# Last layer with down products and pattern scores in rounded parts, low parts on GpSimd, and a new mixing order

**Profiler page.** How to read it: one execution, slowest core, us unless ns; L and a number is a source line. 1 busy time by engine, 2 the same in 40 slices (tenths; PEclk the granted TensorE clock), 3 DMA queues, 4 the chain that set the end, 5 groups by cost and what they waited for, 6 DMA issues and landing times. The chain is left out here.

```text
span 2166.5 us, 35048 instructions
## 1 busy us (share of the span) xinstructions
PE 1986.0 (92%) x11857; PEld 1199.3 (55%) x11874; DVE 1539.7 (71%) x3465; ACT 1036.7 (48%) x2246; POOL 514.4 (24%) x932
## 2 busy tenths in 40 slices
PE   6869999999999999999889999994778999999998
PEld 3433233333333333333289999993646777777776
DVE  7879888777887878778154333323659999999983
ACT  3436667666666667667744444432331222221112
POOL 4663123322222222222223333335500000000000
PEclk9989999999999999999999999997779999999998
DMA  6555011111101111110123222214420000000005
GB/s 200 186 165 221 30 43 52 57 42 39 40 26 35 40 43 43 43 43 11 49 79 117 89 87 86 88 42 144 144 68 1 20 20 20 21 20 20 10 10 160
DMA packets 111780, 143.69 MB, mean 66 GB/s; under 512 B 12152, under 2 KB 96768, under 8 KB 111232
## 3 DMA queue, kind: packets, MB, share of 16 engines
q1 hardware_dynamic: 87248, 98.09, 14.2%
q0 software_dynamic: 10400, 31.47, 4.3%
q10 hardware_dynamic: 13968, 12.06, 1.7%
HBM read 85.10 MB, written 56.10 MB: 65 GB/s over the span
## 5 line engine op out<-in xcount | busy, mean ns | idle before, releaser
L854 ACT ACTIVATE at_wt<-at_B 128x512 f32<-128x512 f32 (+3 forms) x1280 | 607.5, 538 | 278.3 <-PE at_B L953 265.3
L1259 DVE TENSOR_REDUCE at_piece_max<-at_A 128x1 f32<-128x512 f32 x768 | 488.6, 683 | 77.2 <-PE at_A L934 67.9
L971 PE MATMUL at_O<-at_wt,at_v 128*32 128x512 f32 (+3 forms) x2560 | 320.0, 552 | 0.0
L754 POOL TENSOR_SCALAR_AFFINE_SELECT at_wt<-at_wt 128x128 f32<-128x128 f32 x512 | 147.8, 294 | 653.2 <-ACT at_wt L854 644.4
L1256 DVE CUSTOM_DVE_ANT_0 at_junk<-at_A,s_hide 128x128 bf16<-128x128 f32 (+3 forms) x512 | 230.7, 487 | 80.4 <-PE at_A L934 80.0
L1474 PE MATMUL ex_H<-ex_xT,ex_w_in 128*128 128x256 f32 x1920 | 247.3, 285 | 4.0 <-DVE ex_xT L1581 4.0
L1474 PEld LDWEIGHTS ex_H<-ex_xT,ex_w_in 128*128 128x128 f32 x1920 | 236.5, 192 | 4.4 <-DVE ex_w_out L1586 4.4
L1595 DVE TENSOR_TENSOR ex_h<-ex_act_a,ex_H 128x256 f32<-128x256 f32 x160 | 66.8, 417 | 212.4 <-ACT ex_act_a L1523 212.3
L2160 ACT ACTIVATE l_act_g<-l_G 128x512 f32<-128x512 f32 x80 | 47.9, 599 | 300.4 <-PE l_G L2074 241.9
L934 PE MATMUL at_A<-s_k,s_q 96*128 96x512 bf16 (+2 forms) x480 | 164.9, 361 | 26.0 <-PEq L104 9.6
L1516 POOL TENSOR_TENSOR ex_hT<-ex_h,ex_hT 128x256 fp32r<-128x256 f32 x160 | 123.1, 774 | 253.7 <-ACT ex_hT L1527 253.7
(11 more groups left out here) (271 smaller groups left out, 2797.6 us busy)
## 6 DMA issues: line engine op xcount, KB each, us to landing
buf<-at_room POOLq DMA_DIRECT2D x10, 1024.0 KB, 8.7
s_first_rows<-buf SPq DMA_DIRECT2D x40, 256.0 KB, 2.7
expert_out<-ex_y ACTq DMA_DIRECT2D x40, 256.0 KB, 2.2
s_raw_in<-in_W_in SPq DMA_DIRECT2D x8, 1024.0 KB
q_parts<-parts SPq DMA_DIRECT2D x16, 384.0 KB, 3.5
s_down<-in_x SPq DMA_DIRECT2D x8, 512.0 KB, 4.7
xn<-s_raw_in SPq DMA_DIRECT2D x8, 512.0 KB, 5.5
at_v<-v SPq DMA_DIRECT2D x16, 256.0 KB, 3.2
```

What stands on the lines that cost most here:

```text
L754: pool.affine_select(block_, block_, [[1, P]], ALU.is_ge, 0.0, base=0, channel_multiplier=-1).then_inc(hidden, 1)
L854: act.activation(wt[(HP * p + h) % NE_][:, q0:CH], pB_of(p, h, u)[:, q0:CH], ACT.Exp, scale=D ** -0.5).then_inc(wt_ready, 1)
L971: pe.matmul(pO[j % 2][rows, q0:CH], vs[n % 3][:, kt // TPC, kt % TPC, :], wt[(HP * p + h) % NE_][:, q0:CH], start=kt < 2 and not late, sto ...
L1259: ins = dve.tensor_reduce(top, pA[slot % NA][:, 0:w], AX.X, ALU.max)
```

**Old kernel.**

| what | value |
|---|---|
| device time, median of 3 (lowest to highest) | 2156.44 us (2156.32 to 2161.35) |
| the profiled execution: time / span | 2168.27 / 2166.5 us |
| busy, share of the span: TensorE, VectorE, ScalarE, GpSimd | 92%, 71%, 48%, 24% |
| `mixing`, about 1490 to 1598 us: gathering operations of GpSimd | 64 of 0.95 us |
| last layer's sorting operations, 128x1024 | 240 of 1.22 us |
| last layer: scan / low part of x / gate times up, VectorE | 8 of 4.42 / 8 of 1.22 / 80 of 0.68 us |
| `finish`, about 2115 us to the end | ends with a transfer |

**Reference program.**

```python
# attention over 32 fixed patterns, 16 heads of 16; sparsemax in place of softmax
scores = einsum('blhe,bshe->bhls', x @ Wq + bq, patterns @ Wk + bk) / sqrt(16)
z_sorted = -sort(-scores); cum = cumsum(z_sorted)
support = 1 + k * z_sorted > cum                  # k = 1..32
tau = (cum[k_sup - 1] - 1) / k_sup                # k_sup = number in support
out = einsum('bhls,bshd->blhd', max(scores - tau, 0), values) @ Wo + bo
# experts: all 8 on every token, two chosen by score, and a shared one of twice the width
for e in range(8):
    y = (silu(x @ gate[e].T) * (x @ up[e].T)) @ down[e].T
    out += where(token chose e, y * mean share of e, 0)
out += shared_mlp(x)
```

**Change tried.**

- The down weights and the folded score weights go to DRAM as fp32 (`down_raw`, `scores_raw`) when they are made, and come back in `mixing`, where ScalarE rounds them to an fp32r high part and VectorE makes the low part by subtraction, one block of 256 or 512 columns a step from step 3 on.
- In `layer1` scores and down products are three fp32r terms (high x high, high x low, low x high). ScalarE makes the high part of h; GpSimd makes the low parts of h, of the score columns and of x (the last was VectorE's).
- An expert's mean share is multiplied into h by VectorE, in the operation that multiplies gate and up; the scaling of the down weights goes.
- The sort stops one stage earlier: the last stage's pairs are handled by a sum, a minimum, a scan over 1,024 pairs and a subtraction.
- `mixing`: TensorE transposes for the next step ahead, logits come one step later, and ScalarE copies the columns before it normalizes.
- One `sumy` buffer in place of two; half of `mixed` lies in the memory of the normalized rows; the gather loop of `finish` is unrolled on VectorE.

```diff
 # mixing
+            sp.dma_start(scores_raw[:], d["scores_raw"]).then_inc(raw_in, 16)
+            sp.dma_start(down_raw[:], d["down_raw"]).then_inc(raw_in, 16)
...
             pe.wait_ge(consts_in, 32)
-            for t in range(STEPS + 2):
+            turn(0)
+            for t in range(STEPS + 3):
                 if t < STEPS:
                     project(t)
-                if t >= 2:
+                if t + 1 < STEPS:
+                    turn(t + 1)
+                if 2 <= t < STEPS + 2:
                     route(t - 2)
-                    logits(t - 2)
+                if t >= 3:
+                    logits(t - 3)
...
+            turned(0)
             for t in range(STEPS + 2):
-                if t < STEPS:
-                    turned(t)
+                if t == FIRST:
+                    act.wait_ge(raw_in, 32)
+                if weights(0, t):
+                    act.copy(*weights(0, t))
+                if t + 1 < STEPS:
+                    turned(t + 1)
+                if t >= 2:
+                    columns(t - 2)
                 if 1 <= t <= STEPS:
                     normal(t - 1)
-                if t >= 2:
-                    columns(t - 2)
...
+                if weights(1, t):
+                    dve.wait_ge(aT_ready, t + 2)
+                    (low, raw), (high, _) = weights(1, t), weights(0, t)
+                    dve.tensor_tensor(low, raw, high.bitcast(F32), ALU.subtract)
 # layer1, TensorE
-                for k in range(EC):
-                    ins = pe.matmul(pZ[:], xT_score[:, k, t, :], s["to_scores"][:, k, :],
-                                    start=(k == 0), stop=(k == EC - 1))
+                steps = [(a, b, k) for a, b in TERMS for k in range(EC)]
+                for a, b, k in steps:
+                    ins = pe.matmul(pZ[:], xT_score[a][:, k, t, :], s[f"to_scores{b}"][:, k, :],
+                                    start=(a, b, k) == steps[0], stop=(a, b, k) == steps[-1])
...
-                pe.wait_ge(h_ready, MLPS * c + i + 1)
+                pe.wait_ge(h_high, MLPS * c + i + 1)
...
                 for t in range(TPC):
-                    ins = pe.matmul(pD[t // 2][:, t % 2, :], h[i % 2][:, t * P:(t + 1) * P], s["down"][:, ORDER[i], :],
-                                    start=False,
+                    for b in range(2):
+                        pe.matmul(pD[t // 2][:, t % 2, :], h_parts[i % 2][0][:, t * P:(t + 1) * P],
+                                  s[f"down{b}"][:, ORDER[i], :], start=False, stop=False)
+                pe.wait_ge(h_low, MLPS * c + i + 1)
+                for t in range(TPC):
+                    ins = pe.matmul(pD[t // 2][:, t % 2, :], h_parts[i % 2][1][:, t * P:(t + 1) * P],
+                                    s["down0"][:, ORDER[i], :], start=False,
                                     stop=(i == MLPS - 1 and t % 2 == 1))
 # layer1, ScalarE
+            def high_hidden(c, i):
+                act.wait_ge(h_ready, MLPS * c + i + 1)
+                act.copy(h_parts[i % 2][0][:], h[i % 2][:]).then_inc(h_high, 1)
...
+                    if i or c:
+                        high_hidden(c - (i == 0), (i - 1) % MLPS)
                     silu(c, i)
 # layer1, GpSimd
+            def score_lows(c, k):
+                pool.wait_ge(score_cols, COLS * c + k + 1)
+                pool.tensor_tensor(score_view(1, k), score_rows(c, k), score_view(0, k).bitcast(F32),
+                                   ALU.subtract).then_inc(score_low, 1)
+            def low(c):
...
+            def low_hidden(c, i):
+                pool.wait_ge(h_high, MLPS * c + i + 1)
+                pool.tensor_tensor(h_parts[i % 2][1][:], h[i % 2][:], h_parts[i % 2][0][:].bitcast(F32),
+                                   ALU.subtract).then_inc(h_low, 1)
+            for k in range(EC):
+                score_lows(0, k)
+            low(0)
+            for c in range(NCH):
+                for i in range(MLPS):
+                    low_hidden(c, i)
+                    if c + 1 < NCH and i < EC:
+                        score_lows(c + 1, i)
+                    if c + 1 < NCH and i == LOW:
+                        low(c + 1)
 # layer1, VectorE
                 if step == 0:
-                    dve.tensor_tensor_scan(run[:], seg[:], top[:], 0.0, ALU.mult, ALU.add).then_inc(sort_step, 1)
+                    dve.tensor_tensor(tops[:, :, 0], pairs[:, :, 0], pairs[:, :, 1], ALU.add).then_inc(sort_step, 1)
                 elif step == 1:
+                    dve.tensor_tensor(smaller, pairs[:, :, 0], pairs[:, :, 1], ALU.min).then_inc(sort_step, 1)
+                elif step == 2:
+                    dve.tensor_tensor_scan(tops[:, :, 1], seg[:], tops[:, :, 0], 0.0, ALU.mult,
+                                           ALU.add).then_inc(sort_step, 1)
+                elif step == 3:
+                    dve.tensor_tensor(tops[:, :, 0], tops[:, :, 1], smaller, ALU.subtract).then_inc(sort_step, 1)
+                elif step == 4:
...
-                wait(dve, down_made, n - 1)
-                dve.tensor_tensor(h[i % 2][:], act_g[i % 2][:], pU[i % 2][:], ALU.mult).then_inc(h_ready, 1)
+                if ORDER[i] >= NX:
+                    dve.tensor_tensor(h[i % 2][:], h[i % 2][:], pU[i % 2][:], ALU.mult).then_inc(h_ready, 1)
+                else:
+                    e = ORDER[i]
+                    dve.scalar_tensor_tensor(h[i % 2][:], h[i % 2][:], mean[:, e:e + 1], pU[i % 2][:], ALU.mult,
+                                             ALU.mult).then_inc(h_ready, 1)
```

More of the change, by code:

```diff
@@ L124, in latents @@
         sin = sb("sin", [P, S])
-        x = [s["down"][:, u * TPC:(u + 1) * TPC] for u in range(2)]
+        x = [sb(f"x{u}", [P, TPC, E])[:] for u in range(2)]
         stats = sb("stats", [P, TPC, 6])
@@ L535, in attention @@
         FAR = float(1 << 20)
+        down_raw = sb("down_raw", [P, NX + SI // I1, E])
+        scores_raw = sb("scores_raw", [P, EC, H * NPAT])
         def half(i):
@@ L707, in _ @@
                     max_store(n + 1, 0, PER_A * (n + 1) + M0_SLOT + 2)
+                if n == 0:
+                    sp.wait_ge(mlp_kept, KEPT * MLPS)
+                    sp.dma_start(d["down_raw"], down_raw[:]).then_inc(pats_in, 16)
+                    sp.wait_ge(act_step, at_act["to_scores1"])
+                    sp.dma_start(d["scores_raw"], scores_raw[:]).then_inc(pats_in, 16)
+            sp.wait_ge(pats_in, 48)
             assert HPAIRS % 3 == 1
@@ L883, in mlp_copy @@
                 act.wait_ge(turned, 2 * e + 2)
-                act.copy(s["down"][:, e], pD.rearrange("p k n -> p (k n)")).then_inc(mlp_kept, 1)
+                act.copy(down_raw[:, e], pD.rearrange("p k n -> p (k n)")).then_inc(mlp_kept, 1)
             act.wait_ge(pe_step, at_pe["pats"])
@@ L904, in _ @@
                 act.wait_ge(pe_step, at_pe[f"fold{k}"])
-                st.did(act.copy(columns(s["to_scores"][:, k], E), pQ))
+                st.did(act.copy(columns(scores_raw[:, k], E), pQ))
                 mlp_copy(4 + k)
@@ L1661, in mixing @@
         consts_in = sem("consts_in")
+        raw_in = sem("raw_in")
         x_in = [sem(f"x_in{u}") for u in range(NR)]
@@ L1677, in mixing @@
         SUMS, NORM = 5, 8
+        FIRST = 3
         x_rows = d["x"].rearrange("b (t w p) e -> (b t) p w e", p=P, w=2)
@@ L1684, in wait, with weights @@
                 eng.wait_ge(sm, v)
+        def weights(a, t):
+            i = t - FIRST
+            if 0 <= i < EC:
+                return s[f"to_scores{a}"][:, i], scores_raw[:, i]
+            if EC <= i < EC + NX + SI // I1:
+                return s[f"down{a}"][:, i - EC], down_raw[:, i - EC]
+            return None
         block = ctx.enter_context(nc.Block())
@@ L1720, in _, with turn @@
         def _(pe):
-            def project(t):
+            def turn(t):
                 u = t % 2
@@ L1728, in project @@
                 ins.then_inc(aT_made, 1)
+            def project(t):
+                u = t % 2
                 wait(pe, sums, SUMS * (t - 2) + 1)
@@ L1861, in _ @@
             dve.wait_ge(consts_in, 32)
-            for t in range(STEPS + 3):
+            BEHIND = 4
+            for t in range(STEPS + BEHIND):
                 if t < STEPS:
                     total(t, 0)
-                if t >= 3:
-                    choose(t - 3, 0)
+                if weights(1, t):
+                    dve.wait_ge(aT_ready, t + 2)
+                    (low, raw), (high, _) = weights(1, t), weights(0, t)
+                    dve.tensor_tensor(low, raw, high.bitcast(F32), ALU.subtract)
+                if t >= BEHIND:
+                    choose(t - BEHIND, 0)
                 if t < STEPS:
                     total(t, 1)
-                if t >= 3:
-                    choose(t - 3, 1)
+                if t >= BEHIND:
+                    choose(t - BEHIND, 1)
                 if t < STEPS:
                     total(t, 2)
-                if t >= 3:
-                    choose(t - 3, 2)
+                if t >= BEHIND:
```

(115 more changed lines are left out.)

23 lines of the change are left out of this document (10 added, 13 removed).

**Effect.** Slower: a run takes 4.6% more time than it did.

| | before | after |
|---|---|---|
| device time, median (lowest to highest) | 2156.38 us (2150.78 to 2168.04, 10 runs) | 2258.76 us (2251.18 to 2262.86, 10 runs) |
| ratio, 95% interval | | 1.0463 [1.0442, 1.0485] |
| the profiled execution: time / span | 2168.27 / 2166.5 us | 2256.21 / 2254.3 us |
| `mixing`, first gather to the last layer's first copy | 133.9 us | 125.8 us |
| last layer's start, to the first gate-and-up product | 20.8 us | 20.4 us |

The profiled execution of before also spent 7.0 us more ahead of `mixing`, in code that the change hardly touches, and is 12 us above the median. The whole loss is in the loop of the last layer, 102.2 us.

The account below looks back on a forecast made before the run. VectorE, held up by GpSimd's SBUF reads, was to bound the last layer's loop: 2156 + 72 (loop) + 4 (later start) - 10 (mixing), some 2222, less a little hidden waiting, so 2212 us, range 2112 to 2245.

Parts of the forecast that it names:

- this mechanism: Last layer's loop: each GpSimd low part holds up VectorE's two-SBUF-input sorts for most of its length, about 15 us a chunk.
- the length of a chunk: Last layer's loop: VectorE needs about 69 to 70 us a chunk and sets the end, 9 us a chunk more.
- some 10 us off: Last step of the sum: a little waiting hides under VectorE's idle time, taking some 2222 us to 2212.
- the 72 us that the sum had for the loop: Last layer's loop: 9 us a chunk more, 72 over eight chunks.
- TensorE's gain: Last layer's loop: three rounded terms save 31 us on down products, 17 on score products; TensorE falls to about 53 us a chunk.
- The way to the other side: Last layer's loop: GpSimd doesn't hold up sorts, both engines about 56 us a chunk, ending near 2110; faster had 0.28.
- The later start of the last layer: Last layer's start: some 4 us later, since its first products wait for GpSimd.
- The stage `mixing` with its new order: `mixing`: the new order gives back about 10 us, which the prediction couldn't size well.

**Why the prediction had the direction right and the time wrong.**

**Main cause.** The change made the kernel slower because GpSimd's subtractions read SBUF while VectorE sorts. With GpSimd clearing the same tiles in place of subtracting, the kernel took 2145.5 us against the change's 2258.8; with GpSimd subtractions that nothing waits for added to the kernel before, it took 2215.1 against 2161.8. In the last layer's loop VectorE was busy 541.2 us with the reads and 441.2 without: 100 us, or 12.5 for each of its eight chunks of 512 tokens. The prediction had this mechanism, and reckoned about 15 a chunk. The Trainium skill, "SBUF — State Buffer", section "Who interferes with whom", states that a VectorE instruction with two SBUF inputs contends with a GpSimd instruction that reads SBUF, and not with one that only writes. The trace agrees on both: sorting operations of 1.22 us became 2.29 beside subtractions, and none went over 1.231 us beside clearing.

**The step that failed is the length of a chunk.** The prediction let VectorE need "about 69 to 70 us a chunk" and set the end with hardly any idle time, and even took some 10 us off for waiting that would hide under VectorE's idle time: it treated the 4.7 us that VectorE idled in a chunk before as slack that a slower VectorE would use up. Measured are 74.0 us a chunk: 67.7 busy and 6.3 idle. So the 72 us that the sum had for the loop came out as 102.2: VectorE was busy 88.8 us more, where 69 to 70 a chunk would have been 100 or more, but its idle time, reckoned at about nothing, rose from 37.4 to 50.8 us. Much of that idle time was an order of work, not slack. In the last unit of a chunk TensorE's program makes scores, then a down product, then the next chunk's first gate and up. The timeline of the changed kernel (start and length in us, engine, line, operation, shapes, and the idle time before with what ended it):

```profile
1669.62 0.68 DVE L2278 TENSOR_TENSOR l_z<-l_Z,s_score_bias 128x512 f32<-128x512 f32 x1
...
1670.36 2.11 PE L2076 MATMUL l_Z<-s_to_scores,l_xT_score 128*128 128x512 f32 x6 [2.67 <-DVE l_z L2278]
...
1672.27 1.91 PE L2137 MATMUL l_D<-s_down,l_h_part 128*128 128x256 f32 x8
...
1676.20 1.56 PE L2123 MATMUL l_U<-l_xp,s_gate_up 128*128 128x512 f32 x6
...
1677.87 0.69 DVE L2334 TENSOR_TENSOR l_h<-l_h,l_U 128x512 f32<-128x512 f32 x1 [4.11 <-PE l_U L2123]
```

TensorE waited 2.67 us for VectorE to take the scores before; then VectorE waited 4.11 us for TensorE. This happens between all chunks, 28.8 us over seven. The wait was there before the change (eight waits for up products, seven of them between chunks) and grew:

```profile
DVE l_h L2241 <- PE l_U L2079: 22.6, 8, 3.2
```

With the scores moved one unit ahead this wait was gone, VectorE's waits for the scores themselves fell from 16.3 to 4.1 us, it idled 17.8 us in the loop, and the time went from 2258.8 to 2237.5 us, inside the forecast range. So the place of the scores among a chunk's last units, with both of these waits, is what put the result out of the range; it is 21 of the 47 us between forecast and result. How the rest divides isn't shown.

**TensorE's gain did not come.** The prediction had it fall from 59 to 53 us a chunk, with a down product at 387 ns and a score product at 774. Over the loop it was busy 61.1 us a chunk, the products at 507 and 1,050 ns (162.3 us over 320, 67.2 over 64). At a granted clock of 1.00 the sizes were nearly right: four down products in 1.6 us (1888.5 to 1890.1 us of the changed kernel), and just before them six score terms, which make two products, in 1.56:

```profile
1887.09 1.56 PE L2076 MATMUL l_Z<-s_to_scores,l_xT_score 128*128 128x512 f32 x6
```

But TensorE now waits, and behind its longer waits the granted clock is low. Four stretches of the changed kernel (columns: window and its length, busy us and instructions of TensorE, its weight loads, VectorE, ScalarE and GpSimd, then TensorE's granted clock, DMA share, GB/s):

```profile
1874.40:1879.50 5.10, 0.01 (x1) 0.00 (x0) 5.07 (x5) 0.00 (x0) 0.98 (x1) 1.00 0.00 0
1879.50:1882.40 2.90, 2.89 (x7) 2.32 (x8) 0.61 (x1) 0.62 (x1) 1.28 (x1) 0.51 0.00 0
1882.40:1885.00 2.60, 2.60 (x18) 2.42 (x17) 2.50 (x3) 0.00 (x0) 0.00 (x0) 0.89 0.00 0
1885.00:1888.00 3.00, 3.00 (x17) 2.29 (x16) 2.97 (x3) 0.60 (x1) 0.00 (x0) 1.00 0.00 0
```

After 5.1 us without work the granted clock is 0.51, the lower level of 1.2 GHz, and the six score terms take 2.91 us. VectorE then waits 2.35 us for them. So it goes once in each of seven chunks: a wait of 5.1 us, six terms in 2.78 to 2.93 us, and VectorE idle behind them, 16.3 us in all. By the 1.56 us at full clock some 9 of these 16.3 us are the low clock's: an estimate, which no run separates from the waits. With the scores one unit ahead most of this wait went as well.

**The way to the other side was mis-sized.** The prediction named, as its strongest rival, GpSimd slipping in without holding up the sorts, at 56 us a chunk and 2110 us. With GpSimd only clearing the low parts a chunk took 60.2 us and the kernel 2145.5, 0.8% below the kernel before: with the order wait at the end of each chunk (25.8 us there) and another 24.9 us in which TensorE waits for VectorE to take scores, neither engine was full (VectorE 441, TensorE 450 of 482 us).

**The small terms.** The later start of the last layer, put at 4 us, didn't come (20.4 us to the first gate-and-up product, against 20.8), though TensorE waited 5.8 us for the first low parts and VectorE's first operations there were held up too: two of 0.42 us took 1.7 us each beside GpSimd's low parts of the score columns. The stage `mixing` with its new order was 8.1 us shorter in the profiled executions, where 10 were reckoned.

**What to carry to other kernels.**

An idle engine is free only if it shares nothing with the busy one: before handing GpSimd a tensor that it must read from SBUF, count VectorE's operations with two SBUF inputs in that stage, and charge most of each GpSimd operation to VectorE. Here GpSimd's subtractions in the loop, at their shortest, add up to some 141 us (80 of 1.27, 14 of 1.54, 7 of 2.59) and cost VectorE 100; the 108 added to the kernel before add up to some 112 and cost it 68. Doing the change's subtractions on VectorE itself took 67 us of it. And idle time at the seam between two iterations isn't slack until the order of the work there has been read: here it stayed when the bound moved to another engine.

**What the runs showed of the hardware.**

- The holding up goes both ways, and in the timelines shown it follows the order of arrival: a GpSimd subtraction of 1.04 us took 3.02 behind a VectorE operation of 2.28 us, and a sorting operation of 1.22 us took 2.29 behind a subtraction. Though VectorE's sorting operations follow one another without a gap, GpSimd was not kept out for long: its subtractions of h took 1.55 us in the median and 2.62 at most, against 1.27 at the shortest.
- The held-up time counts as busy. VectorE showed 541 of 592 us busy and looked like an engine with more work; here the spread of one form's durations, 1.21 to 2.59 us for the same shape, tells it apart.
- An operation with one SBUF input was stretched too, and there the order was another. In the first layer of the kernel before, VectorE's addition of a constant to a 128x4 tile, one SBUF input and 0.17 us by itself, took 2.15 us: it began at 25.48 us beside a GpSimd operation, and ended at 27.63, right behind a second one (26.45 to 27.60 us). Why the second came first isn't shown.
